# First norm and first queries and keys in tiles of 128 tokens, dummy matmuls in the last norm, and new step orders in a fused two-block transformer kernel

## The chip, the cores and the metric

One Trainium2 chip, all 8 of its cores. Each core works on two of the 16 sequences by itself; no core waits for another. The time of a run is that of its slowest core, in device microseconds. TensorE, VectorE, ScalarE, GpSimd and SyncE are the five engines of a core; the profile calls them PE, DVE, ACT, POOL and SP.

## What is computed

For each of 16 sequences of 256 tokens by 128 features (float32):

```python
h = layernorm(x) * (1 + ca) + sa                  # ca, sa, ga, cb, sb, gb from silu(c) @ wmod
x = x + ga * attention(h)                         # 16 heads, 8 wide keys, 64 wide values, causal
h = layernorm(x) * (1 + cb) + sb
x = x + gb * stack(h)                             # 2 layers, 8 heads of 64
# each layer of the stack: shift_token, q k v, l2norm of q and k, rotary, attention in a window of 64,
# y = y + o @ wo;  h = layernorm(shift_token(y)) * g + b;  y = y + (a * gelu(gate)) @ w2 + b2
```

There are thus four norms for each sequence: norm 0 ahead of the first attention, norm 1 ahead of the stack, norms 2 and 3 in its two layers.

## The kernel before, in words

Features lie on the 128 partitions and the tokens along the row. One sequence is one tile of 256 columns. The two sequences of a core (s = 0 and 1) go through the same stages, and their steps are interleaved on each engine so that one fills the waits of the other.

**The order is written out by hand.** Every engine has small generators, each a list of steps in a fixed order, and a string of letters in `ORDER` (lines 84 to 98) that says which generator runs its next step; `follow` (line 101) plays it. On PE: `s` scores of four causal heads or of a local group, `t` transposes of one head's probabilities (L435), `v` probabilities by values (L455 causal, L475 local), `a` and `b` the rest of sequence 0 and of sequence 1. On ACT: `e` the exponentials of a head (L633, L641), `k` evacuations of transposes, `c` evacuations of contexts, `a` and `b`. On DVE: `m` the masked maxima (L791, L806), `k` evacuations (L826), `r` reciprocals of the sums, `c` contexts (L844), `x` and `y` the rotary steps (L927 and the helper at L272), `a` and `b`. On POOL: `n` the normalisation of probabilities (L347, L353), `a` and `b` the scaling of keys (L363), `l` tables. An engine executes its instructions in the order issued, so a waiting instruction holds all behind it; between engines there are only semaphores.

**A norm** (`ln`) is spread over three engines: PE multiplies by a centring matrix (L484), ACT squares (L666), PE takes the mean (L489), ACT takes Ln (L669) and Exp with scale -0.5 (L671) to get 1/sqrt, DVE multiplies (L850) and applies scale and shift (L858). Norm 0 of sequence 0 is the start of the program. Its centred values and means stand in two PSUM banks, D0[0] and D1[0]; then one matmul for the queries and one for the keys (L506) fill the same two banks, ACT writes four masked copies of the queries (L678), DVE copies the keys (L873), the scores of the first four heads follow (L404), and DVE's masked maxima on them (L791) release the first exponentials (L633).

**Dummy matmuls.** `warm(n)` (L378 to L382) issues n bf16 matmuls of 128 by 256 on a tile of ones; their result is never read. `WARM = [16, 4, 14]`: 16 at the very start, 4 between centring and mean of the first norm, 14 behind its mean and the first two modulation products (L387).

**Function tables of ScalarE.** A table set with Ln and Exp is loaded at the start (L619). Gelu (L730) lies in another set and gets its load in front of it. After the three Gelus of a layer comes a step of its own that loads the Ln and Exp set again (L732). If an Ln or Exp is issued while that set is not the one loaded, a load is put in front of it automatically. The last steps of ScalarE's order before, written out: both norm steps of sequence 0's norm 3, sequence 0's Gelus, the two steps of sequence 1's norm 3 (square; Ln and Exp), sequence 1's Gelus, the reload step of sequence 0, that of sequence 1.

**The end.** The last MLP of sequence 1 uses four banks (`mlp_places`): L600 its first products, L730 the Gelus, L957 gate times value, L606 its second product, L964 the result, then the store (L321).

Of the kernel before, what the change touches and what calls it, by code (L numbers as in the profile page):

```python
# [22 lines left out]
ALU = mybir.AluOpType  # L23
# [26 lines left out]
WARM = [16, 4, 14]  # L50
# [28 lines left out]
def evac_by_vector(i):  # L79
# [6 lines left out]
        "aaaasaaasaatstbtbttvbtbstbtbtvtstbtbtstvtaaataatvtstaaatatvtstattvtatatabtbaatvatbatbavsbbbbababtsbb"  # L86
        "btbvtbbatbabvsbbaasatatvtabtabvabbaaabbaaabababbbbaabbabsbabbabstbtsbbvtsattvtaaatvatabvbabbabbaaabb"
        "bbabb"),
    "act": (
        "aaaaaaeeeaeeekabebeekecbbbbeeekebeeecebkeeeeckceeeakeeceaeekeeaaakacaacaaaaceababebbebbebbbbbbbbeeae"  # L90
        "aeaabbaaaaabbaaaabbabbbbeaabbebebebbeeeeaaabbbab"),
    "dve": (
        "aaammmmarammmmrrakkmkbmmrmkbrmkmkmrmbkrmkmmkmbrmrkmkmkrmrkmkrakmmmrkmkrmkmmakrrkakaaaakaxxxakxakxxxm"
        "xbrmbmmrbbkbrkbcbrkbyybyybkyyyycmmarmrkmrkarckkcaaababaaaaaxbbbxabaxxabbbxxxbbmxyybyrbmybmrmkyyyykrm"
        "mrckrmkrmkrckrakckacbaaabbabbbab"),
    "pool": (
        "nnnlnnnnlnnnlnnlnnnnaaaannnbbnbbnnnnaaaabbnbbnnnnnnn"),
# [54 lines left out]
def build(nc, xT_in, wmod_in, qk_in, wv_in, wo_a_in, wqkv_in, qks_in, wo_l_in, w1_in, w2_in, cols_in,  # L152
          masks_in, lnmats_in, tables_in, out):
    with ExitStack() as ctx:
# [106 lines left out]
        N_KZ = 1  # L261
# [40 lines left out]
        def at(s, n):  # L302

            return (D0[s if n else 0], D1[s if n else 0])
# [67 lines left out]
        def _(pe):  # L372
# [21 lines left out]
            def scores():  # L394
                for c in range(NQ):
                    s, g = c * QUAD // HA, c % QG
                    need("qz", s, g + 1)
                    need("kz", s, 1)
                    if c:
                        pe.wait_ge(maxed, c * QUAD)  # L400
                    for t, keys, cols in ((0, slice(0, P), slice(0, P)), (1, slice(0, T), slice(P, P + T))):
                        for j in range(QUAD):
                            rows = slice(j * ROWS, (j + 1) * ROWS)
                            last = mm(banks[j][:, cols], qzc[s][rows, g, t * P:(t + 1) * P], kc[s][rows, keys], start=True, stop=True)  # L404
# [76 lines left out]
            def ln(s, n, src):  # L481

                xc, var = at(s, n)
                mm(xc[:, 0:T], centre, src, start=True, stop=True).then_inc(S["ln_xc"][s], 1)  # L484
# [3 lines left out]
                need("ln_sq", s, n + 1)  # L488
                mm(var[:, 0:T], mean, sq[s][:], start=True, stop=True).then_inc(S["ln_var"][s], 1)  # L489
                if (s, n) == (0, 0):  # L490
# [3 lines left out]
                    warm(WARM[2])  # L494
                yield

            def start(s):
# [5 lines left out]
                need("ln_h", s, 1)  # L503
                pe.wait_ge(L["w_qk"], 16)
                for a, bank in enumerate((D1[0], D0[0])):
# [525 lines left out]
```

## Time and profile before

| | us |
|---|---|
| median of 3 runs | 180.15 (180.03 to 180.41) |
| the profiled execution, its own time | 180.14 |
| its slowest core (1), first to last instruction | 178.3 |
| all eight cores | 175.9 to 178.3 |
| PE busy, of the slowest core | 154.9 (87%) |
| DVE busy | 130.3 (73%) |
| ACT busy | 127.6 (72%) |
| POOL busy | 55.9 (31%) |

How to read it: the span is the time between a core's first and last instruction; 180.14 is 1.84 us more, for what lies around it. Busy shares are means over the whole program. A row of the timeline gives start, length, engine, line, what is written from what, and how many instructions are merged; in brackets stands how long the engine was idle before it and what ended that.

### The profile page before, as it was taken

Reading aid. Unit: us, or ns where it says so; the run is one execution under the profiler, and the core shown is the slowest. Engines: PE = TensorE matmul, PEld = TensorE weight load, DVE = VectorE, ACT = ScalarE, POOL = GpSimd, SP = SyncE. Lnnn points to the kernel's source line nnn. Section 1 sums busy time; section 2 is a strip of 40 time slices with the busy share of each in tenths; the row PEclk is TensorE's granted clock in tenths of the full one; section 3 lists DMA queues with packets and bytes.
Section 4 is the critical chain, followed back from the end, with each engine's and each line's share of the span. In section 5 each row is a group of like instructions: output and inputs, shape, how many; then the busy total and the mean of one; then the engine's idle time right before and its main releaser. Section 6 shows DMA issues by size and latency. Waiting matters only on the chain.

```text
span 178.3 us, 3844 instructions; the slowest of 8 cores (175.9 to 178.3 us)
## 1 busy us (share of the span) xinstructions
PE 154.9 (87%) x1278; PEld 105.7 (59%) x1278; DVE 130.3 (73%) x494; ACT 127.6 (72%) x403; POOL 55.9 (31%) x82
## 2 busy tenths in 40 slices
PE   7988889999998999976979679897997597998593
PEld 5753565567664558852667468553664486875382
DVE  1349688775779599768899885566999999875343
ACT  3259799993799874669934967389778979526923
POOL 0003845765853622113520440002132525600000
PEclk9999999999999999999999999999999999999969
DMA  5999800000000002000020000000200200000001
GB/s 136 242 312 322 291 16 0 0 4 0 0 6 0 0 2 64 0 4 2 0 59 4 0 0 4 0 0 2 61 0 4 59 4 0 4 0 2 0 0 59
DMA packets 3251, 7.39 MB, mean 41 GB/s; under 512 B 544, under 2 KB 1696, under 8 KB 3104
## 3 DMA queue, kind: packets, MB, share of 16 engines
q1 hardware_dynamic: 2800, 6.63, 12.4%
q10 hardware_dynamic: 432, 0.53, 1.3%
q8 instruction: 10, 0.16, 0.4%
q14 instruction: 9, 0.07, 0.1%
HBM read 5.84 MB, written 0.26 MB: 34 GB/s over the span
## 4 chain that ended last, share of the span: by engine, by line
PE 59%; DVE 22%; ACT 11%; issue 5%; POOL 1%; DVEq 0%
PE ps_t L435 10%; PE ps_d L539 7%; PE ps_v L455 7%; DVE prob_local L806 6%; PE ps_d L556 5%; PE ps_d L600 5%; PE ps_v L475 4%; DVE probT L826 4%; PE ps_s L404 3%; PE ps_v L382 2%; DVE rot L927 2%; PE ps_d L581 2%; PE ps_d L522 2%; PE ps_d L582 2%; DVE ss L896 2%
## 5 line engine op out<-in xcount | busy, mean ns | idle before, releaser
L347 POOL TENSOR_TENSOR prob_causal<-prob_causal,inv_causal 128x256 f32<-128x256 f32 (+1 forms) x32 | 25.6, 826 | 30.7 <-DVE inv_causal L833 30.7
L826 DVE COPY probT<-ps_t 128x384 f32<-128x384 f32 (+1 forms) x40 | 24.3, 607 | 10.0 <-PE ps_t L435 9.9
L633 ACT ACTIVATE prob_causal<-prob_causal,nmx_causal 128x128 f32<-128x128 f32 x64 | 28.3, 447 | 1.2 <-DVE nmx_causal L791 1.2
L353 POOL TENSOR_TENSOR prob_local<-prob_local,inv_local 128x512 f32<-128x512 f32 x16 | 16.6, 1039 | 32.4 <-DVE inv_local L837 32.4
L641 ACT ACTIVATE prob_local<-prob_local,nmx_local 128x128 f32<-128x128 f32 x64 | 24.9, 393 | 2.3 <-DVE nmx_local L806 2.0
L556 PE MATMUL ps_d<-w_qkv,hs 128*128 128x512 f32 x48 | 24.2, 606 | 1.6 <-DVE hs L857 0.9
L363 POOL TENSOR_TENSOR raw<-raw,rn 128x256 f32<-128x256 f32 x16 | 9.5, 612 | 36.2 <-DVE rn L914 36.2
L435 PE MATMUL ps_t<-tables,prob_causal 128*128 128x128 f32 x96 | 16.7, 282 | 2.8 <-DVE probT L826 2.8
L435 PEld LDWEIGHTS ps_t<-tables,prob_causal 128*128 128x128 f32 x96 | 10.5, 140 | 14.2 <-issue 11.6
L806 DVE CUSTOM_DVE_ANT_0 prob_local<-ps_s,masks,rn 128x128 f32<-128x128 f32 x64 | 18.3, 346 | 0.9 <-PE ps_s L420 0.7
L581 PE MATMUL ps_d<-tables,rot 128*128 128x128 f32 x64 | 15.0, 276 | 1.0 <-DVE rot L272 0.9
L582 PE MATMUL ps_d<-tables,rot 128*128 128x128 f32 x64 | 14.8, 272 | 0.0
L719 ACT ACTIVATE qkT<-ps_d 128x512 f32<-128x512 f32 x16 | 9.4, 595 | 7.3 <-PE ps_d L582 7.3
L435 PE MATMUL ps_t<-tables,prob_local 128*128 128x128 f32 x64 | 10.1, 280 | 4.8 <-DVE probT L826 4.3
L600 PE MATMUL ps_d<-hT,w 128*128 128x256 f32 x42 | 11.8, 402 | 2.8 <-DVE hT L858 1.7
L927 DVE TENSOR_TENSOR rot<-raw,table 128x512 f32<-128x512 f32 x16 | 12.1, 758 | 0.7 <-POOL raw L363 0.7
L633 ACT ACTIVATION_READ_ACCUMULATOR prob_causal<-prob_causal,nmx_causal 128x1 f32 x64 | 12.3, 193 | 0.0
L641 ACT ACTIVATION_READ_ACCUMULATOR prob_local<-prob_local,nmx_local 128x1 f32 x64 | 12.2, 191 | 0.0
L556 PEld LDWEIGHTS ps_d<-w_qkv,hs 128*128 128x128 f32 x48 | 8.0, 189 | 7.1 <-issue 3.3
L455 PE MATMUL ps_v<-probT,rot 128*64 128x256 f32 (+1 forms) x128 | 12.2, 332 | 0.0
L697 ACT ACTIVATE squares<-ps_d 128x512 f32<-128x512 f32 x16 | 9.6, 600 | 3.5 <-PE ps_d L556 3.2
L791 DVE CUSTOM_DVE_ANT_0 prob_causal<-ps_s,masks 128x128 f32<-128x128 f32 (+1 forms) x32 | 9.9, 353 | 2.8 <-PE ps_d L404 2.8
(112 smaller groups left out, 338.4 us busy)
## 6 DMA issues: line engine op xcount, KB each, us to landing
w_qkv<-in_wqkv SPq DMA_DIRECT2D x1, 1536.0 KB, 13.6
vl<-vl SPq DMA_DIRECT2D x8, 128.0 KB, 2.3
w<-in_w SPq DMA_DIRECT2D x1, 768.0 KB, 15.4
w_v<-in_wv SPq DMA_DIRECT2D x1, 512.0 KB, 7.4
w_oa<-in_wo_a SPq DMA_DIRECT2D x1, 512.0 KB, 9.4
w_ol<-in_wo_l SPq DMA_DIRECT2D x1, 512.0 KB, 15.0
w<-in_w SPq DMA_DIRECT2D x1, 384.0 KB, 15.8
tables<-in_tables SPq DMA_DIRECT2D x1, 320.0 KB, 7.9
```

Of the source, the lines that this page charges most:

```text
L347: last = nc.gpsimd.tensor_tensor(p, p, inv[0][:, two, t:t + 1].broadcast_to(p.shape), ALU.mult)
L353: nc.gpsimd.tensor_tensor(p, p, inv[1][:, i % NR[1], :].rearrange("p (w b) -> p w b", b=1).broadcast_to(p.shape), ALU.mult).then_inc(norme ...
L435: last = nc.tensor.transpose(ps_t[:, b * P:(b + 1) * P], prob[m][:, i % NR[m], b * P:(b + 1) * P], ident)
L455: last = mm(ps_v[j * DV:(j + 1) * DV, cols], V[s][:, t, v:v + DV], probT[0][:, (c * QUAD + h) % NPT[0], of], start=t == 0, stop=t == 1)
L556: return mm(bank[s], hs[s][:, t * P:(t + 1) * P], w_qkv[:, l, c * UW:(c + 1) * UW], start=True, stop=True)
L581: mm(DB[n % 2][s][:, cols], rot1[s][:, n, cols], ident, start=j == 0, stop=False, is_transpose=True)
L582: last = mm(DB[n % 2][s][:, cols], rot2[s][:, n, cols], ident, start=False, stop=j == HL // 2 - 1, is_transpose=True)
L600: last = mm(place, w_1[:, l, g, c * P:(c + 1) * P], hT[s][:], start=True, stop=True)
L633: A(p[:, cols], p[:, cols], ACT.Exp, scale=-1.0, bias=nmx[0][:, slot, t:t + 1], accum_out=sums[0][:, slot, t:t + 1]).then_inc(exped, 1)
L641: A(p[:, cols], p[:, cols], ACT.Exp, scale=-1.0, bias=nmx[1][:, slot, b:b + 1], accum_out=sums[1][:, slot, b:b + 1]).then_inc(exped, 1)
L806: last = V_.tensor_tensor_reduce(out=prob[1][:, slot, b * P:(b + 1) * P], in0=ps_s[:, j, p * T + t * P:p * T + (t + 1) * P], in1=mask_loca ...
L826: V_.tensor_copy(probT[m][:, i % NPT[m], :], ps_t[:, 0:n]).then_inc(kept, 1)
```

## The change

The first norm of sequence 0 is done in two pieces of 128 tokens, each with its own pair of banks, and so are its query and key products and the first query copy and the key copies; the first scores wait for the pieces they need. The keys' two pieces stand in ps_t and ps_v, so the second group of modulation products, which is written into ps_v, waits for the copies of the keys. `WARM` gets two more numbers for the last norm of sequence 1: 3 dummy matmuls between its centring and its mean, 12 behind the mean. The four order strings are new.

Written out, ScalarE's last steps are now: sequence 0's norm 3 in two steps, its Gelus, its reload step, then sequence 1's norm 3 in two steps, its Gelus, its reload step. On PE the first product of sequence 0's last MLP (two steps of it) now stands ahead of the last two steps of sequence 1's output projection, and all three of its steps ahead of sequence 1's last centring; before, one of them stood ahead of those and the third behind the mean. On DVE the last context copy but one now stands ahead of the last probability evacuation but one. In the middle, sequence 0's first MLP now comes ahead of the local attention of sequence 1 in that layer, and the maxima of that attention among and behind it.

```diff
@@ -47,7 +47,7 @@
 UW = INNER
 ROWS = QG * DK
 
-WARM = [16, 4, 14]
+WARM = [16, 2, 12, 3, 12]
 
 NSB = 2
 QUAD = 4
@@ -83,18 +83,18 @@
 
 ORDER = {
     "pe": (
-        "aaaasaaasaatstbtbttvbtbstbtbtvtstbtbtstvtaaataatvtstaaatatvtstattvtatatabtbaatvatbatbavsbbbbababtsbb"
-        "btbvtbbatbabvsbbaasatatvtabtabvabbaaabbaaabababbbbaabbabsbabbabstbtsbbvtsattvtaaatvatabvbabbabbaaabb"
+        "aaaasasaatstatatbtbtstvtbbtvtstbtbtvtbbtsataaatvaaatasatattstaatatvtaatvtabatbatbbtsatvtavsbbbbtbtbv"
+        "tbbatbbvabaabaabbaasbbaasaattaatvtabvbabbababaabbsbaabbbsbbbbbtbbbtsvtbbtsvataaatavatbbtavabbabbaabb"
         "bbabb"),
     "act": (
-        "aaaaaaeeeaeeekabebeekecbbbbeeekebeeecebkeeeeckceeeakeeceaeekeeaaakacaacaaaaceababebbebbebbbbbbbbeeae"
-        "aeaabbaaaaabbaaaabbabbbbeaabbebebebbeeeeaaabbbab"),
+        "aaaaaaeeeeeekaeeeaebkbeeecbbbkbeeecbkeebceeeekceeaeaekeeaaaaekceaaceaaaekaaecaecebbebbbbbbabbabbaabb"
+        "eeeeaaaaaababaaabbaaeebbbbbbebbbbeebbeeeaaaabbbb"),
     "dve": (
-        "aaammmmarammmmrrakkmkbmmrmkbrmkmkmrmbkrmkmmkmbrmrkmkmkrmrkmkrakmmmrkmkrmkmmakrrkakaaaakaxxxakxakxxxm"
-        "xbrmbmmrbbkbrkbcbrkbyybyybkyyyycmmarmrkmrkarckkcaaababaaaaaxbbbxabaxxabbbxxxbbmxyybyrbmybmrmkyyyykrm"
-        "mrckrmkrmkrckrakckacbaaabbabbbab"),
+        "aaammmmarmmmmrrakmmkrakmmrkmkbkmrmmbkrkmkmmrbmkrbkmmrkrmmakmmkrmkmarmkmrakaakmamxxrkaakaxxakxxrkmxkx"
+        "kmrmrbkmrkbrckbbbkbcbyabybyybayyyymamaarmmrkarrkakckaacaabxxxaaxbaxxxxmbbbmbrmrbbbmbbbyybyybkyrykmyr"
+        "ykrmckmrcmkakrrckakacbaabbbabbab"),
     "pool": (
-        "nnnlnnnnlnnnlnnlnnnnaaaannnbbnbbnnnnaaaabbnbbnnnnnnn"),
+        "nnnnnlnnlnnnnlnnnlanaanannnnbbbbnnnnaaaannbbbnbnnnnn"),
 }
 
 
@@ -299,9 +298,35 @@
 
             return c // 2 % NS, c // (2 * NS), c % 2
 
-        def at(s, n):
-
-            return (D0[s if n else 0], D1[s if n else 0])
+        def pieces(s, n):
+
+            return [slice(t * P, (t + 1) * P) for t in range(NT)] if (s, n) == (0, 0) else [slice(0, T)]
+
+        def upto(s, n, k=0):
+
+            return sum(len(pieces(s, m)) for m in range(n)) + k + 1
+
+        def at(s, n, k=0):
+
+            if (s, n) == (0, 0):
+                return (D0[k][:, 0:P], D1[k][:, 0:P])
+            return (D0[s if n else 0][:, 0:T], D1[s if n else 0][:, 0:T])
+
+        def queries_at(t):
+
+            return DB[t][0][:, 0:P]
+
+        def keys_at(t):
+
+            return (ps_t[:, 0:P], ps_v[:, T:T + P])[t]
+
+        def keys_done(s):
+
+            return 1 if s else NT
+
+        def queries_done(s, g, t):
+
+            return g + 1 if s else max(t + 1, g + NT * (g > 0))
 
         @block.sync
         def _(sp):
@@ -394,11 +419,12 @@
             def scores():
                 for c in range(NQ):
                     s, g = c * QUAD // HA, c % QG
-                    need("qz", s, g + 1)
-                    need("kz", s, 1)
                     if c:
                         pe.wait_ge(maxed, c * QUAD)
+                    need("ln_xn", s, upto(s, 0, len(pieces(s, 0)) - 1))
                     for t, keys, cols in ((0, slice(0, P), slice(0, P)), (1, slice(0, T), slice(P, P + T))):
+                        need("qz", s, queries_done(s, g, t))
+                        need("kz", s, 1 if s else t + 1)
                         for j in range(QUAD):
                             rows = slice(j * ROWS, (j + 1) * ROWS)
                             last = mm(banks[j][:, cols], qzc[s][rows, g, t * P:(t + 1) * P], kc[s][rows, keys], start=True, stop=True)
@@ -480,18 +506,23 @@
 
             def ln(s, n, src):
 
-                xc, var = at(s, n)
-                mm(xc[:, 0:T], centre, src, start=True, stop=True).then_inc(S["ln_xc"][s], 1)
+                for k, cols in enumerate(pieces(s, n)):
+                    mm(at(s, n, k)[0], centre, src[:, cols], start=True, stop=True).then_inc(S["ln_xc"][s], 1)
                 yield
                 if (s, n) == (0, 0):
                     warm(WARM[1])
-                need("ln_sq", s, n + 1)
-                mm(var[:, 0:T], mean, sq[s][:], start=True, stop=True).then_inc(S["ln_var"][s], 1)
+                elif s and n > DEPTH:
+                    warm(WARM[3])
+                for k, cols in enumerate(pieces(s, n)):
+                    need("ln_sq", s, upto(s, n, k))
+                    mm(at(s, n, k)[1], mean, sq[s][:, cols], start=True, stop=True).then_inc(S["ln_var"][s], 1)
                 if (s, n) == (0, 0):
                     pe.wait_ge(L["wmod_first"], 16)
                     pe.wait_ge(setup, 5)
                     modulation(mod_first, (0, 1))
                     warm(WARM[2])
+                elif s and n > DEPTH:
+                    warm(WARM[4])
                 yield
 
             def start(s):
@@ -500,21 +531,30 @@
                 pe.wait_ge(L["lnmats"], 16)
                 pe.wait_ge(L[f"xT{s}"], 16)
                 yield from ln(s, 0, xT[:, s, :])
-                need("ln_h", s, 1)
                 pe.wait_ge(L["w_qk"], 16)
-                for a, bank in enumerate((D1[0], D0[0])):
-                    mm(bank[:, 0:T], w_qk[:, a * P:(a + 1) * P], hT[s][:], start=True, stop=True
-                       ).then_inc(S["qk_ps"][s], 1)
-                    yield
+                if s:
+                    need("ln_h", s, upto(s, 0))
+                    for a, bank in enumerate((D1[0], D0[0])):
+                        mm(bank[:, 0:T], w_qk[:, a * P:(a + 1) * P], hT[s][:], start=True, stop=True
+                           ).then_inc(S["qk_ps"][s], 1)
+                        yield
+                else:
+                    pe.wait_ge(setup, MODS[0])
+                    for t, cols in enumerate(pieces(s, 0)):
+                        need("ln_h", s, upto(s, 0, t))
+                        mm(queries_at(t), w_qk[:, 0:P], hT[s][:, cols], start=True, stop=True).then_inc(S["qk_ps"][s], 1)
+                        mm(keys_at(t), w_qk[:, P:], hT[s][:, cols], start=True, stop=True).then_inc(S["qk_ps"][s], 1)
+                        yield
                 if s == 0:
                     pe.wait_ge(L["wmod_rest"], 16)
+                    need("kz", s, keys_done(s))
                     modulation(mod_rest, range(2, 6))
                     yield
 
             def values(s):
                 pe.wait_ge(L["w_v"], 16)
-                need("qz", s, QG)
-                need("kz", s, N_KZ)
+                need("qz", s, queries_done(s, QG - 1, 0))
+                need("kz", s, keys_done(s))
                 for t in range(NT):
                     if t:
                         need("v_sb", s, 2 * t)
@@ -661,18 +701,29 @@
                     yield
 
             def ln(s, n):
-                xc, var = at(s, n)
-                need("ln_xc", s, n + 1)
-                A(sq[s][:], xc[:, 0:T], ACT.Square).then_inc(S["ln_sq"][s], 1)
-                yield
-                need("ln_var", s, n + 1)
-                A(rstd[s][:], var[:, 0:T], ACT.Ln, bias=bias[:, 0:1]).then_inc(S["ln_log"][s], 1)
-                need("ln_log", s, n + 1)
-                A(rstd[s][:], rstd[s][:], ACT.Exp, scale=-0.5).then_inc(S["ln_rstd"][s], 1)
+                for k, cols in enumerate(pieces(s, n)):
+                    need("ln_xc", s, upto(s, n, k))
+                    A(sq[s][:, cols], at(s, n, k)[0], ACT.Square).then_inc(S["ln_sq"][s], 1)
+                yield
+                for k, cols in enumerate(pieces(s, n)):
+                    need("ln_var", s, upto(s, n, k))
+                    A(rstd[s][:, cols], at(s, n, k)[1], ACT.Ln, bias=bias[:, 0:1]).then_inc(S["ln_log"][s], 1)
+                    need("ln_log", s, upto(s, n, k))
+                    A(rstd[s][:, cols], rstd[s][:, cols], ACT.Exp, scale=-0.5).then_inc(S["ln_rstd"][s], 1)
                 yield
 
             def start(s):
                 yield from ln(s, 0)
+                if s == 0:
+                    for t, cols in enumerate(pieces(s, 0)):
+                        need("qk_ps", s, 2 * t + 1)
+                        A(qzc[s][:, 0, cols], queries_at(t), ACT.Copy, scale=head_q[:, 0:1]).then_inc(S["qz"][s], 1)
+                    yield
+                    for g in range(1, QG):
+                        A(qzc[s][:, g, :].rearrange("p (a t) -> p a t", t=P), ps_d[:, 0, :, 0:P], ACT.Copy, scale=head_q[:, g:g + 1]
+                          ).then_inc(S["qz"][s], 1)
+                        yield
+                    return
                 need("qk_ps", s, 1)
                 for g in range(QG):
                     A(qzc[s][:, g, :], D1[0][:, 0:T], ACT.Copy, scale=head_q[:, g:g + 1]).then_inc(S["qz"][s], 1)
@@ -846,16 +897,17 @@
 
 
             def ln(s, n, g, b, shifted=False):
-                need("ln_rstd", s, n + 1)
-                V_.tensor_tensor(xn[s][:], at(s, n)[0][:, 0:T], rstd[s][:], ALU.mult).then_inc(S["ln_xn"][s], 1)
-                need("ln_xn", s, n + 1)
-                h = D // 2
-                if shifted:
-
-                    for dst, src, c in ((hs[s][0:h, :], xn[s][0:h, :], slice(0, h)),
-                                        (hs[s][h:D, 1:T], xn[s][h:D, 0:T - 1], slice(h, D))):
-                        V_.tensor_scalar(dst, src, g[c], b[c], ALU.mult, ALU.add).then_inc(S["sh"][s], 1)
-                V_.tensor_scalar(hT[s][:], xn[s][:], g, b, ALU.mult, ALU.add).then_inc(S["ln_h"][s], 1)
+                for k, cols in enumerate(pieces(s, n)):
+                    need("ln_rstd", s, upto(s, n, k))
+                    V_.tensor_tensor(xn[s][:, cols], at(s, n, k)[0], rstd[s][:, cols], ALU.mult).then_inc(S["ln_xn"][s], 1)
+                    need("ln_xn", s, upto(s, n, k))
+                    h = D // 2
+                    if shifted:
+
+                        for dst, src, c in ((hs[s][0:h, :], xn[s][0:h, :], slice(0, h)),
+                                            (hs[s][h:D, 1:T], xn[s][h:D, 0:T - 1], slice(h, D))):
+                            V_.tensor_scalar(dst, src, g[c], b[c], ALU.mult, ALU.add).then_inc(S["sh"][s], 1)
+                    V_.tensor_scalar(hT[s][:, cols], xn[s][:, cols], g, b, ALU.mult, ALU.add).then_inc(S["ln_h"][s], 1)
                 yield
 
             def shift(s, src):
@@ -869,8 +921,13 @@
                     shift_and_scale()
                     yield
                 yield from ln(s, 0, mods[:, 1, s:s + 1], mods[:, 0, s:s + 1])
-                need("qk_ps", s, 2)
-                V_.tensor_copy(kc[s], D0[0][:, 0:T]).then_inc(S["kz"][s], 1)
+                if s:
+                    need("qk_ps", s, 2)
+                    V_.tensor_copy(kc[s], D0[0][:, 0:T]).then_inc(S["kz"][s], 1)
+                else:
+                    for t, cols in enumerate(pieces(s, 0)):
+                        need("qk_ps", s, 2 * t + 2)
+                        V_.tensor_copy(kc[s][:, cols], keys_at(t)).then_inc(S["kz"][s], 1)
                 yield
                 if s == 0:
                     others()
```

## Rows read from the trace of the kernel before

**Rows 1.** Cores: span and mean granted TensorE clock of each.

```profile
core 1: 178.3 us, clock 0.990
core 2: 176.9 us, clock 1.000
...
core 6: 178.3 us, clock 0.990
```

**Rows 2.** Stretches of core 1: busy time by engine, granted clock (PEclk), DMA.

```profile
20.00:40.00 20.00, 18.42 (x151) 10.91 (x151) 15.77 (x77) 19.28 (x75) 12.70 (x20) 1.00 0.10 37
...
105.00:115.00 10.00, 9.53 (x68) 7.45 (x65) 6.14 (x14) 4.41 (x7) 1.04 (x1) 1.00 0.01 2
```

**Rows 3.** Timeline of core 1, first norm to first exponentials: start, length, what.

```profile
7.00 0.48 ACT L669 ACTIVATE rstd<-ps_d,bias 128x256 f32<-128x256 f32 x1 [0.87 <-PE ps_d L489]
...
7.16 1.69 PE L382 MATMUL ps_v<-ones 128*128 128x256 bf16 x14
...
7.60 0.16 DVE L766 COPY mods<-ps_t 128x2 f32<-128x2 f32 x1
...
8.48 0.41 DVE L858 TENSOR_SCALAR hT<-xn,mods 128x256 f32<-128x256 f32 x1
...
8.95 1.13 PE L506 MATMUL ps_d<-hT,w_qk 128*128 128x256 f32 x4
9.69 1.57 ACT L678 ACTIVATE raw<-ps_d,lnmats 128x256 f32<-128x256 f32 x4 [1.77 <-PE ps_d L506]
10.12 0.42 DVE L873 COPY raw<-ps_d 128x256 f32<-128x256 f32 x1 [1.22 <-PE ps_d L506]
...
10.99 0.41 PE L404 MATMUL ps_s<-raw 32*128 32x256 f32 x2
...
11.81 0.29 DVE L791 CUSTOM_DVE_ANT_0 prob_causal<-ps_s,masks 128x128 f32<-128x128 f32 x1 [1.26 <-PE ps_d L404]
...
12.02 0.42 DVE L791 CUSTOM_DVE_ANT_0 prob_causal<-ps_s,masks 128x256 f32<-128x256 f32 x1
...
12.48 0.40 ACT L633 ACTIVATE prob_causal<-prob_causal,nmx_causal 128x128 f32<-128x128 f32 x1 [1.22 <-DVE nmx_causal L791]
...
12.89 0.49 ACT L633 ACTIVATE prob_causal<-prob_causal,nmx_causal 128x256 f32<-128x256 f32 x1
```

**Rows 4.** Timeline of core 1, both sequences' last norms.

```profile
157.21 0.39 ACT L666 ACTIVATE sq<-ps_d 128x256 f32<-128x256 f32 x1 [3.13 <-PE ps_d L484]
...
159.41 0.42 DVE L850 TENSOR_TENSOR xn<-ps_d,rstd 128x256 f32<-128x256 f32 x1 [0.90 <-ACT rstd L671]
...
160.20 0.68 DVE L844 COPY ctxT<-ps_v 128x512 f32<-128x512 f32 x1
...
163.24 1.21 ACT L730 ACTIVATE rot<-ps_d,cols 128x256 f32<-128x256 f32 x3 [0.40 <-PE ps_d L600]
...
164.32 0.39 ACT L666 ACTIVATE sq<-ps_d 128x256 f32<-128x256 f32 x1
...
164.74 1.28 ACT L669 ACT_TABLE_LOAD   x1
...
166.52 1.28 ACT L671 ACT_TABLE_LOAD   x1
...
168.34 0.42 DVE L850 TENSOR_TENSOR xn<-ps_d,rstd 128x256 f32<-128x256 f32 x1 [1.48 <-ACT rstd L671]
...
175.71 0.48 DVE L964 SCALAR_TENSOR_TENSOR xn<-ps_t,mods,rstd 128x256 f32<-128x256 f32 x1 [0.40 <-PE ps_t L606]
```

**Rows 5.** Stretches of core 1 at the end.

```profile
168.00:169.00 1.00, 0.00 (x0) 0.00 (x0) 0.63 (x2) 0.98 (x2) 0.00 (x0) 1.00 0.00 0
...
171.00:172.00 1.00, 1.00 (x4) 0.73 (x4) 0.00 (x0) 0.33 (x1) 0.00 (x0) 0.50 0.00 0
```

**Rows 6.** Timeline of core 2, VectorE, the same two steps.

```profile
168.58 0.42 DVE L850 TENSOR_TENSOR xn<-ps_d,rstd 128x256 f32<-128x256 f32 x1 [1.48 <-ACT rstd L671]
...
174.26 0.48 DVE L964 SCALAR_TENSOR_TENSOR xn<-ps_t,mods,rstd 128x256 f32<-128x256 f32 x1 [0.40 <-PE ps_t L606]
```

More of the change, by code:

```diff
@@ L260, in build @@
         S = {n: [sem(f"{n}{s}") for s in range(NS)] for n in names}
-        N_KZ = 1
         MODS = (7, 7 + 6)
@@ L591, in mlp @@
                 yield from ln(s, 2 + l, hs[s][:])
-                need("ln_h", s, 3 + l)
+                need("ln_h", s, upto(s, 2 + l))
                 pe.wait_ge(L["w_1"], 16)
```

## The prediction

> **What bounds the kernel now.** I read the list of cores first, then the busy times by stretch, then the timeline at the two ends, where one sequence has no partner to fill its waits.
>
> The list of cores shows two groups: cores 1 and 6 take 178.3 us at a mean clock of 0.990, core 2 takes 176.9 us at 1.000 [rows 1]; no core at 1.000 or 0.998 takes longer than that. So the time is set by cores that lose clock somewhere. The stretches say where: on core 1 TensorE does nothing from 168 to 169 us and is at half clock, the 1.2 GHz level, from 171 to 172 [rows 5]. Between the last norm's multiplication and the last result core 1 takes 175.71 - 168.34 = 7.37 us [rows 4], core 2, at full clock, 174.26 - 168.58 = 5.68 us [rows 6]. The fall costs 1.69 us.
>
> In the middle no engine is alone the bound. From 20 to 40 us ScalarE is busy 19.28 of 20; from 105 to 115 ScalarE only 4.41 and VectorE 6.14 of 10 [rows 2].
>
> At the start everything is one chain: norm, queries and keys, key copy at 10.12, scores, first maximum at 11.81, first exponential at 12.48 [rows 3]. ScalarE, which then has exponentials without a gap, sets the pace behind it, so what the chain gains should be kept.
>
> In the last norm of sequence 1 ScalarE loads a table at 164.74 and another at 166.52, 1.28 us each: the square is at 164.32, the multiplication on VectorE at 168.34, 4.02 us later. For sequence 0 the same two are at 157.21 and 159.41, 2.20 us apart [rows 4].
>
> **The change, part by part.**
>
> (1) The start. A half-width step costs more than half: VectorE's maximum takes 0.29 us for 128 columns and 0.42 for 256, ScalarE's exponential 0.40 and 0.49 [rows 3]. So a halved VectorE step of 0.42 is taken as 0.28 and ScalarE saves 0.09 of its duration. Ln and Exp of both pieces take 4 steps; the first pair starts about 0.5 us earlier, since it needs only half of the centring, square and mean, and the second ends at about the old 7.9 us (Ln at 7.00 for 0.48, then Exp for about as long). The modulation values are ready at 7.60 + 0.16 = 7.76, as before. Four VectorE steps of 0.28 with 0.04 between them end at 9.02; the old one ended at 8.48 + 0.41 = 8.89 [rows 3]: 0.13 later. The old four product instructions took 1.13; the last piece has two, about 0.43 less, so 0.70, ending at 9.02 + 0.06 + 0.70 = 9.78 where it was 8.95 + 1.13 = 10.08. The key copy then runs from 9.82 to 10.10 in place of 10.12 to 10.54. Only the second tile's scores are behind it: the first pair of them ran at 10.99 for 0.41 and the second ended some 0.2 later, 0.63 us, so from 10.2 to 10.83, and the maximum follows 0.19 later, at 11.02 in place of 11.81. That is 0.79; I take 0.7, as ScalarE has two query copies for one. Bounds: 0.9 if the halves cost nothing more, and 0.2 lost if two more steps on each engine come out fully exposed. Fewer dummy matmuls (2 for 4, 12 for 14) remove what could hold the mean and the first queries, and nothing else waits for them. The modulation products now wait for the key copies, but they already stood behind scores that need them: nothing. The second score group is now ahead of the first values, so PE waits there for four maxima; covered, as ScalarE has four heads of exponentials (0.40 + 0.49 us each) from them. Were that cover gone, the price is the wait: four maxima of 0.29 + 0.42, 2.8 us, less the modulation products and the lead of the first, about 1.5.
>
> The Trainium skill, "VectorE: DVE Perf Modes", section on the TRN2 errata, says small operands pay a fixed latency each and advises tiles of at least 512 elements; by it the halving speaks against itself. The rows (0.29 for half of what takes 0.42) agree that there is a fixed part.
>
> (2) The tables. Sequence 0's reload step now stands ahead of sequence 1's square. One load in place of two, and it runs while sequence 1's projection, residual and shift are still under way: sequence 0's Gelus ran at 163.24 because the product they need stood behind the projection that waits for the context copy at 160.20 [rows 4]; in the new order that product is ahead of it, so they can start some 2 us earlier, and the load behind them (Gelus 1.2, load 1.28) ends before the shifted input is centred. Then square to multiplication is 2.20, not 4.02: 1.8 us gained. Two shifts of the neighbours cancel: the context copy ahead of the second last evacuation costs 0.6 (0.68 less overlap), the projection that no longer stands behind the MLP's products gives about 0.6. Bounds: 0.5, if the load starts only where the square was (164.32 + 1.28, then 2.20, against 4.02), and 2.8 if the copy costs nothing.
>
> The Trainium skill, "ScalarE: Activation LUTs", section on what ACT_TABLE_LOAD costs, adds a drain of about 1.38 us to each switch, 2.66 in all. Here the Ln follows the load at 166.03, 1.29 after 164.74, so the trace shows the load alone. By the page the same step would give up to 2.8 more for two drains.
>
> (3) The dummy matmuls of the last norm. Three lie where PE waits for the square, twelve where it waits for Ln, Exp and VectorE, about 2.2 us in all, two of them filled before by other products. Fourteen of the first norm took 1.69 us [rows 3], 0.12 each, so 12 take 1.4; two second products of sequence 0 follow (0.9, from 1.13 for two products with their latency), 2.3 together: level with the moment the next input is ready, so at most 0.3 lost. The gain is the fall of the clock that doesn't come: on core 1 1.69 us [rows 4, 6]. The kernel's time then goes by cores such as core 2, at 176.9 [rows 1], so 178.3 - 176.9 = 1.4 is gained. Bounds: 0.3 lost, 1.7 gained.
>
> (4) The new orders elsewhere. The work is the same; only its gaps can change. The rows bound it by what a stretch leaves idle: VectorE idles 3.9 us of 105 to 115 [rows 2], where sequence 0's MLP and sequence 1's projection were alone. The new order puts the maxima of sequence 1's local attention next to that MLP; nearly all of the idle, 3.7 us, is the best end. The worst end, short of the rival below, is a second stretch like this for ScalarE, which idles 5.6 us in it: half, 2.8 us lost. I take 0.5 gained, near nothing, as the old orders kept TensorE busy 18.42 of the 20 us from 20 to 40 and 9.53 of 10 from 105 to 115 [rows 2].
>
> **The sum.** 180.14 - 0.7 - 1.8 - 1.4 - 0.5 = 175.7 us. The profiled execution's 180.14 stands 0.01 under the median of the runs, so it is 175.7 for the median too.
>
> **Rivals.**
>
> *The clock falls all the same* (15%). PE still waits for the square and for the second Gelus; dummy matmuls of 1.6 us may not hold the clock on every core, and the slowest counts. For: three cores of eight lose it today, at an idle stretch that others have as well. Against: the fall comes behind an empty 168 to 169 [rows 5], and that is what gets filled. 175.7 + 1.4 = 177.1.
>
> *The halves save nothing* (10%). The fixed part of each step, on three engines, eats what the overlap gives: 175.7 + 0.7 = 176.4.
>
> *The middle gains much* (10%). VectorE's idle time of 105 to 115 is filled, 3.7 for the 0.5 taken: 175.7 - 3.2 = 172.5. For: the work to fill it stands next to it now. Against: what is moved there was cover elsewhere.
>
> *The Gelus in the middle block* (8%, the one that ends slower). In the new ScalarE order sequence 0's first Gelus with both loads, 1.28 + 1.21 + 1.28 = 3.8 us, stand between the second and third query-key evacuation of sequence 1's first layer, and sequence 1's between those of sequence 0's second layer. Before, the first pair stood behind all of those evacuations and the second among sequence 0's projections. If what stands behind them is urgent, PE has no scores, VectorE no maxima: twice 3.8 is 7.5 lost, 175.7 + 7.5 = 183.2. Against: PE and VectorE have the other sequence's work there. It ends slower once more than 4.4 + 0.4 us of the 7.5 is exposed.
>
> **How the numbers follow.** The forecast has 57%: 175.7, its own range 174.4 to 177.2. About 0.2%, 0.36 us, is what a measurement can tell from no change. Faster by more needs under 179.8; all cases but the Gelus' give it, 92%, and of their 8% I count 3 points as within 0.2% and 5 as slower. The range leaves out the rival that ends slower and the far half of the one at 172.5, some 13%: 173.2 to 178.0, the top for a lost clock with a table load that stays half exposed.
>
> **What would show it.** Right: the first maximum near 11.1 us; one table load between sequence 0's and sequence 1's last Gelus beside the one for the latter, and 2.2 us from square to multiplication; 5.7 us from there to the last result on every core, with the clock at 1.00; all cores within 1.5 us. The square of sequence 0's last norm, 157.21 before [rows 4], tells what start and middle gave together: near 156. Wrong: a clock of 0.5 behind the last norm, a load at L669 or L671, new PE or VectorE gaps around the Gelus at 80 to 125 us.

## The result and the profile after

The changed kernel takes 177.91 us, the median of 4 runs (177.80 to 177.93), against 180.14 us (180.03 to 180.41): a ratio of 0.988, with a 95% interval of 0.986 to 0.991. It is 2.23 us faster, where 4.45 were forecast. The direction was right; the size was half. In some executions, of whichever kernel, all cores of one die run at a lower clock (195.11 us in one of the four of the kernel with both pauses filled, below); the ratios leave these out, and the medians, which keep them, would move by at most 0.03 us.

The list of cores of the changed kernel (span, mean granted clock):

```profile
core 0: 176.1 us, clock 0.971
core 1: 171.3 us, clock 1.000
core 2: 171.7 us, clock 1.000
core 3: 176.1 us, clock 0.970
core 4: 175.3 us, clock 0.981
core 5: 172.0 us, clock 1.000
core 6: 175.1 us, clock 0.981
core 7: 171.9 us, clock 1.000
```

Four cores take 171.3 to 172.0 us, better than was forecast for the slowest (175.7 less the 1.84 around the span is 173.9). The other four take 175.1 to 176.1, and theirs are the clocks below 1. This is one execution; in the other three 7, 5 and 7 of the eight cores have a clock below 0.995, and the time is the same within 0.13 us. Before, what separated the slowest cores from the rest was one fall of the clock at the end [rows 1, 5]. It is not there now; core 0 is at half clock elsewhere. Stretches of core 0, in the columns of [rows 2] (stretch, length; busy time and count of PE, PEld, DVE, ACT, POOL; granted clock; DMA share, GB/s):

```profile
12.00:14.00 2.00, 0.92 (x12) 0.92 (x16) 1.83 (x14) 2.00 (x10) 0.00 (x0) 0.58 0.98 301
14.00:16.00 2.00, 2.00 (x10) 0.83 (x7) 1.47 (x11) 1.51 (x9) 1.60 (x2) 0.50 0.95 324
...
18.00:20.00 2.00, 2.00 (x21) 1.09 (x20) 0.69 (x1) 0.87 (x3) 2.00 (x3) 0.71 0.93 296
...
106.00:108.00 2.00, 0.89 (x5) 0.72 (x6) 1.66 (x5) 2.00 (x12) 1.20 (x2) 0.97 0.00 0
108.00:110.00 2.00, 2.00 (x3) 0.67 (x2) 0.77 (x2) 0.56 (x3) 1.88 (x2) 0.50 0.00 0
110.00:112.00 2.00, 2.00 (x14) 1.13 (x14) 0.86 (x2) 1.38 (x4) 0.00 (x0) 0.67 0.03 8
```

There are two falls: from about 12.3 us to past 18 (the stretch of 12 to 14 has a mean clock of 0.58), and at 108 to 111. Core 3 falls at about the same two places; on cores 4 and 6 the first fall begins only at about 14 us, so it can come behind the pause as well as in it. The timeline of core 0 shows what TensorE did ahead of the first:

```profile
7.65 0.34 DVE L910 TENSOR_SCALAR hT<-xn,mods 128x128 f32<-128x128 f32 x1
...
10.71 0.29 DVE L842 CUSTOM_DVE_ANT_0 prob_causal<-ps_s,masks 128x128 f32<-128x128 f32 x1 [1.04 <-PE ps_d L430]
...
13.08 0.58 PE L430 MATMUL ps_s<-raw 32*128 32x128 f32 x2 [1.56 <-DVE nmx_causal L842]
```

```profile
14.68 3.78 PE L562 MATMUL ps_d<-w_v,hT 128*128 128x512 f32 x4
```

The first maximum is at 10.71, against 11.81 on core 1 before [rows 3]. The cores differ by more than a microsecond here, so the mean of the eight is the better number: 10.75 against 11.57, 0.82 earlier. After the modulation products TensorE has nothing for 1.56 us: its next instruction is a score of the second group, which waits for the four maxima. Behind it two value products of 512 columns (four instructions in the trace) take 3.78 us. On core 1, after the same wait:

```profile
12.39 0.38 PE L430 MATMUL ps_s<-raw 32*128 32x128 f32 x2 [1.56 <-DVE nmx_causal L842]
...
13.26 1.98 PE L562 MATMUL ps_d<-w_v,hT 128*128 128x512 f32 x4
```

```profile
12.00:14.00 2.00, 1.61 (x18) 1.02 (x19) 1.79 (x12) 2.00 (x10) 0.28 (x1) 1.00 1.01 326
```

The same pause of 1.56 us ends here in full clock, and the value matmuls take 1.98. So a pause is not a price by itself; it is an opening for a fall that comes on some cores and not on others, and the kernel's time is that of the slowest core.

Ahead of the second fall TensorE has two pauses, 0.69 and 1.67 us, each in front of a transpose that waits for POOL, and then two query-key products of 512 columns:

```profile
104.79 0.65 PE L461 MATMUL ps_t<-tables,prob_local 128*128 128x128 f32 x4 [0.69 <-POOL prob_local L378]
107.11 0.66 PE L461 MATMUL ps_t<-tables,prob_local 128*128 128x128 f32 x4 [1.67 <-POOL prob_local L378]
107.60 3.53 PE L596 MATMUL ps_d<-w_qkv,hs 128*128 128x512 f32 x4
```

On core 1 the same two pauses end in full clock and the same products take 1.98 us.

The last norm, timeline of core 0:

```profile
164.10 1.28 ACT L783 ACT_TABLE_LOAD   x1
...
165.60 0.38 ACT L706 ACTIVATE sq<-ps_d 128x256 f32<-128x256 f32 x1 [0.22 <-PE ps_d L510]
...
167.80 0.42 DVE L902 TENSOR_TENSOR xn<-ps_d,rstd 128x256 f32<-128x256 f32 x1 [2.08 <-ACT rstd L712]
...
173.48 0.48 DVE L1021 SCALAR_TENSOR_TENSOR xn<-ps_t,mods,rstd 128x256 f32<-128x256 f32 x1 [0.40 <-PE ps_t L646]
```

One load (164.10) where there were two; 2.20 us from square to multiplication where there were 4.02 [rows 4]; 5.68 from there to the last result, that of core 2 before [rows 6]. The square of sequence 0's last norm, named in the prediction as the mark of what start and middle gave, is at 155.79 on core 0, near the 156 that was forecast, but this is luck: on the four full-clock cores it is at 150.96 to 151.66, and core 0 has lost the rest in its two falls.

### The profile page after: what moved, and what is told of

The parts are those of the page before. It is cut to its first block, busy times and chain, and to the rows that moved or that the text cites. A ratio compares the mean times of both kernels' runs of the same rounds, so it can differ in the third digit from the quotient of the medians.

```text
span 176.1 us, 3904 instructions; the slowest of 8 cores (171.3 to 176.1 us)
## 1 busy us (share of the span) xinstructions
PE 160.1 (91%) x1297; PEld 108.5 (62%) x1297; DVE 131.2 (74%) x497; ACT 127.2 (72%) x406; POOL 56.6 (32%) x82
## 4 chain that ended last, share of the span: by engine, by line
PE 68%; DVE 17%; ACT 10%; issue 2%; POOL 1%; DVEq 0%; ACTq 0%; POOLq 0%
PE ps_d L596 10%; PE ps_t L461 9%; PE ps_v L481 7%; PE ps_d L579 6%; PE ps_d L640 4%; PE ps_s L430 4%; PE ps_d L562 4%; PE ps_v L501 4%; PE ps_v L407 4%; ACT prob_local L681 3%; PE ps_d L621 2%; PE ps_d L510 2%; DVE prob_local L857 2%; PE ps_d L622 2%; PE ps_d L518 2%
## 5 line engine op out<-in xcount | busy, mean ns | idle before, releaser
L378 POOL TENSOR_TENSOR prob_local<-prob_local,inv_local 128x512 f32<-128x512 f32 x16 | 17.2, 1084 | 34.9 <-DVE inv_local L888 34.9
L596 PE MATMUL ps_d<-w_qkv,hs 128*128 128x512 f32 x48 | 25.8, 644 | 0.8 <-ACT raw L749 0.5
L461 PEld LDWEIGHTS ps_t<-tables,prob_causal 128*128 128x128 f32 x96 | 11.0, 143 | 12.0 <-issue 10.8
L953 DVE TENSOR_REDUCE ss<-squares 128x8 f32<-128x512 f32 x16 | 10.8, 680 | 2.6 <-ACT squares L748 2.4
L673 ACT ACTIVATION_READ_ACCUMULATOR prob_causal<-prob_causal,nmx_causal 128x1 f32 x64 | 12.3, 192 | 0.0
L640 PE MATMUL ps_d<-hT,w 128*128 128x256 f32 x42 | 11.1, 394 | 0.7 <-ACT rot L781 0.4
## 6 DMA issues: line engine op xcount, KB each, us to landing
w<-in_w SPq DMA_DIRECT2D x1, 768.0 KB, 15.9
```

The source lines that it names most:

```text
L378: nc.gpsimd.tensor_tensor(p, p, inv[1][:, i % NR[1], :].rearrange("p (w b) -> p w b", b=1).broadcast_to(p.shape), ALU.mult).then_inc(norme ...
L461: last = nc.tensor.transpose(ps_t[:, b * P:(b + 1) * P], prob[m][:, i % NR[m], b * P:(b + 1) * P], ident)
L596: return mm(bank[s], hs[s][:, t * P:(t + 1) * P], w_qkv[:, l, c * UW:(c + 1) * UW], start=True, stop=True)
L640: last = mm(place, w_1[:, l, g, c * P:(c + 1) * P], hT[s][:], start=True, stop=True)
L673: A(p[:, cols], p[:, cols], ACT.Exp, scale=-1.0, bias=nmx[0][:, slot, t:t + 1], accum_out=sums[0][:, slot, t:t + 1]).then_inc(exped, 1)
```

## Experiments

Each kernel ran beside the kernel before on its chip, whose median in the three batches was 180.13, 180.12 and 180.04; differences between kernels of different batches are no surer than these agree. "Dummies" are the matmuls of `warm`.

**Where the clock falls.** Four kernels in one batch, all made from the changed one. First, one of the two value products back ahead of the second score group. The expectation says "the first two value products", and the name says "values first", but the order moves one letter: a single product (two instructions in the trace), where the kernel before had both there:

```diff
-        "aaaasasaatstatatbtbtstvtbbtvtstbtbtvtbbtsataaatvaaatasatattstaatatvtaatvtabatbatbbtsatvtavsbbbbtbtbv"
+        "aaaasaasatstatatbtbtstvtbbtvtstbtbtvtbbtsataaatvaaatasatattstaatatvtaatvtabatbatbbtsatvtavsbbbbtbtbv"
```

> The changed kernel, but the first two value products stand ahead of the second score group again on TensorE. Theory A (the wait of 1.56 us for the maxima ahead of the second score group lets the clock of some cores fall at 12 to 13 us, and that costs them about 3 us in the stretch up to 19.5 us): the half-clock stretch at 12 to 20 us is gone on all cores; the second fall, at 106 to 111 us, is another gap and may stay on some cores, which then are 1 to 1.5 us behind; the time is 174.8 to 176.0, against 177.9. Theory B (which cores lose the clock is set by when they start and not by this gap): three or four cores still show half clock at 12 to 20 us, time 177.5 to 178.3.

Measured: 175.99 us (175.96 to 176.01), ratio 0.977 (0.975 to 0.978). Stretches of core 2:

```profile
12.00:14.00 2.00, 1.41 (x14) 0.58 (x17) 1.90 (x16) 2.00 (x11) 0.00 (x0) 1.00 1.00 274
14.00:16.00 2.00, 1.51 (x14) 0.35 (x6) 1.90 (x15) 2.00 (x10) 1.15 (x2) 1.00 1.00 338
...
106.00:108.00 2.00, 2.00 (x3) 0.68 (x2) 0.77 (x2) 0.49 (x2) 1.85 (x2) 0.50 0.00 0
```

TensorE of the same core:

```profile
11.82 1.10 PE L562 MATMUL ps_d<-w_v,hT 128*128 128x512 f32 x2
13.52 0.38 PE L430 MATMUL ps_s<-raw 32*128 32x128 f32 x2 [0.59 <-DVE nmx_causal L842]
```

The one product takes the pause from 1.56 to 0.59 us. The time is at the upper end of theory A's range. The first stretch at half clock is gone on all eight cores. Two cores take 171.7 and 171.9 and are at full clock; the other six, at 0.989 to 0.990, take 173.7 to 174.2, and core 2 shows why: the second fall stayed. It costs such a core about 2, not 1 to 1.5; the kernel's time loses less by it (1.50, below), as at full clock throughout the slowest core takes 172.7.

Second, the order left alone and the pause filled (`warm` gets a second argument, the place that the dummies write):

```diff
                 for c in range(NQ):
                     s, g = c * QUAD // HA, c % QG
+                    if c == 1:
+                        need("qz", 0, queries_done(0, QG - 1, 0))
+                        warm(14, D0[0][:, T:2 * T])
                     if c:
                         pe.wait_ge(maxed, c * QUAD)
```

> The changed kernel with 14 dummy matmuls in the first gap (ahead of the second score group's wait, in an idle half of a bank), the order left as it is. Theory A (the idle stretch itself, not the order, lets the clock fall): no half clock at 12 to 20 us on any core, time 174.8 to 176.0, as with the values first. Theory B (the values' later place costs the time): like the changed kernel on its undisturbed cores plus the delay, 177.5 to 178.3.

Measured: 175.99 us (175.95 to 176.12), to the hundredth the time of the reordered one, and again no core is at half clock from 8 to 104 us. So the later place of the values costs nothing by itself; the clock does.

Third, the second pause filled, ahead of the waits of transposes 36 and 37 (counted from 0):

```diff
+                    if i in (36, 37):
+                        warm(6 if i == 36 else 13)
                     pe.wait_ge(normed, norms_done(i + 1))
```

> The changed kernel with 6 and 13 dummy matmuls in the second gap (ahead of the waits of the 37th and 38th transposes, 103 to 107 us). Theory A (two falls, each with its own gap): the stretch at 106 to 111 us is at full clock on all cores, the first fall stays; the time is 176.3 to 177.2. Rival: the second fall is a late effect of the first fall's delay and dummies there change nothing, 177.5 to 178.3.

Measured: 176.46 us (176.38 to 176.48), in the range of theory A. Stretches of core 5, its slowest:

```profile
14.00:16.00 2.00, 2.00 (x10) 0.83 (x7) 1.48 (x11) 1.52 (x9) 1.56 (x2) 0.50 0.94 299
...
106.00:108.00 2.00, 1.76 (x15) 1.32 (x14) 1.87 (x8) 2.00 (x11) 1.04 (x1) 1.00 0.00 0
108.00:110.00 2.00, 2.00 (x8) 0.99 (x7) 1.16 (x3) 1.26 (x5) 1.95 (x2) 1.00 0.04 8
```

The second fall is gone on all cores, the first stays on seven: two separate places.

Fourth, both:

> Both gaps filled with dummy matmuls. Theory A: all eight cores at full clock from 6 us on, spans 171.3 to 172.2, the time 173.2 to 174.3. If a third weak place exists, one or more cores still show a stretch at half clock and the time is above 175.

Measured: 174.49 us, ratio 0.968 (0.966 to 0.970), every core at 1.000. It is 0.2 above the expected range. TensorE of core 1:

```profile
11.92 1.69 PE L407 MATMUL ps_d<-ones 128*128 128x256 bf16 x14
13.62 0.38 PE L433 MATMUL ps_s<-raw 32*128 32x128 f32 x2
...
14.48 1.98 PE L567 MATMUL ps_d<-w_v,hT 128*128 128x512 f32 x4
```

Spans of its slowest and its fastest core:

```profile
core 1: 172.7 us, clock 1.000
...
core 7: 171.7 us, clock 1.000
```

Fourteen dummies (1.69 us) stand where the pause was, the score still starts 2.37 us behind the first maximum, as on core 0 of the changed kernel, and the value products take 1.98. Against the changed kernel, filling both is worth 177.91 - 174.49 = 3.42 us: 1.97 for the first fall (176.46 against 174.49), 1.50 for the second (175.99 against 174.49).

**What each other part is worth,** with both pauses filled as a base at full clock. One value product first and the second pause filled:

> Values ahead of the second score group and 19 dummy matmuls in the second gap. Theory (each of the two gaps costs by the clock alone): full clock on all cores, 174.0 to 174.8, the same as with both gaps filled by dummies (174.49). If the first products' order matters by itself, it differs from 174.49 by more than 0.4.

Measured: 174.46 us. Either cure of the first pause does.

Without the dummies of the last norm:

```diff
-WARM = [16, 2, 12, 3, 12]
+WARM = [16, 2, 12, 0, 0]
```

> Both gaps filled, but the 3 and 12 dummy matmuls of the last norm taken away. Theory (they save a fall of the clock at the end, on core 1 of the kernel before 1.69 us): some cores show half clock within 3 us of the last norm's multiplication and their spans are 1.5 to 2 us longer than the others', the time is 175.8 to 176.5. Rival (with the single table load TensorE's pause is short enough by itself): no fall, and the time is 174.2 to 174.6.

Measured: 174.53 us, cores at 0.999 and 1.000: the rival. TensorE of its slowest core:

```profile
165.19 1.13 PE L645 MATMUL ps_d<-hT,w 128*128 128x256 f32 x4 [1.13 <-DVE hT L915]
```

On core 1 of the kernel before the same pause was 1.66 us:

```profile
169.27 1.18 PE L600 MATMUL ps_d<-hT,w 128*128 128x256 f32 x4 [1.66 <-DVE hT L858]
```

It is 1.13 now, and no core fell. In the new order, with its one load, the last dummies save nothing (174.53 against 174.49). That it is the shorter pause which keeps the clock is likely, not shown.

The first norm whole (kernel before with the new orders, both fillings and the last dummies; its start keeps the 4 and 14 dummies):

> The first norm, queries and keys whole, as in the kernel before, with the new orders, both gaps filled and the dummies of the last norm. Theory (the pieces bring the first maximum forward by 1.1 us, and ScalarE's exponentials keep that to the end): 175.3 to 175.9 against 174.49. Rival (the pieces' gain is taken up by later waits): 174.4 to 174.9.

Measured: 175.20 us (175.08 to 175.30), between the two ranges. The pieces, with their shorter runs of dummies, are worth 0.71. The first maxima of the latest cores are at 11.25 with pieces and 11.99 without, 0.74 apart, so nearly all of it lasts to the end.

The two loads put back (sequence 1's last norm ahead of sequence 0's reload step):

```diff
-        "eeeeaaaaaababaaabbaaeebbbbbbebbbbeebbeeeaaaabbbb"),
+        "eeeeaaaaaababaaabbaaeebbbbbbebbbbeebbeeeaaabbbab"),
```

> Both gaps filled, new orders, but ScalarE's last steps as before (two automatic loads between the square and the multiplication of the last norm). Prediction's term: 1.8 us lost against 174.49, so 176.1 to 176.5, with 4.0 us from square to multiplication. If the Gelus being earlier in the new order already gives most of it, the loss is under 1 us, 174.9 to 175.4.

Measured: 176.08 us (175.78 to 176.19), 0.02 under the expected range: 1.59 lost. Timeline of core 4:

```profile
161.98 0.38 ACT L711 ACTIVATE sq<-ps_d 128x256 f32<-128x256 f32 x1 [1.52 <-PE ps_d L515]
162.38 1.28 ACT L715 ACT_TABLE_LOAD   x1
...
163.68 0.47 ACT L715 ACTIVATE rstd<-ps_d,bias 128x256 f32<-128x256 f32 x1
...
164.17 1.28 ACT L717 ACT_TABLE_LOAD   x1
...
165.98 0.42 DVE L907 TENSOR_TENSOR xn<-ps_d,rstd 128x256 f32<-128x256 f32 x1 [3.88 <-ACT rstd L717]
```

From square to multiplication it takes 4.00 us again. The Ln starts 1.30 after the load before it. The Trainium skill, "ScalarE: Activation LUTs", section on what ACT_TABLE_LOAD costs, adds a drain of about 1.38 us for every switch; this trace does not agree, neither here nor in the time: the two loads, partly hidden, cost 1.59 together.

**Single parts on the kernel before.** The old order strings in the changed kernel:

> The changed kernel with the four old order strings: pieces and dummies only. Theory: the start gains 1.1, the dummies end the fall behind the last norm (1.4 to 1.7), two table loads stay and there are no new gaps; 177.3 to 178.0. Rival (the idle stretch around the two table loads is too long for 12 dummies): cores with half clock at the end and 178.7 to 179.3.

Measured: 178.08 us (177.93 to 178.16), 0.08 above the expected range, every core at 0.998 or 1.000. The falls come with the new orders. Against the kernel before with the last dummies alone (178.65, below) the pieces give 0.57 here, not the 1.1 that was expected.

The new orders alone, in the kernel before:

> The kernel before with the four new order strings and nothing else (4 and 14 dummies at the start, none in the last norm). Theory (the orders open both gaps, whatever the norm's pieces do): half clock at about 13 to 20 us and 107 to 111 us on some cores, as in the changed kernel, no fall at the end (one table load), 177.9 + 0.7 for the missing pieces: 178.2 to 179.0. If the gaps need the pieces, full clock and 175.2 to 175.8.

Measured: 179.53 us (179.03 to 179.70), 0.53 above the range. In the profiled execution all eight cores are below full clock (0.970 to 0.980), in the other six seven or eight. Stretches of core 6, its slowest:

```profile
14.00:16.00 2.00, 1.54 (x16) 0.97 (x16) 1.41 (x9) 2.00 (x10) 0.31 (x1) 0.50 0.99 332
...
110.00:112.00 2.00, 2.00 (x3) 0.66 (x3) 0.68 (x2) 1.09 (x2) 1.22 (x2) 0.50 0.00 0
```

Its pauses there are 1.65 and 1.66 us. So neither the pauses nor the falls need the pieces. Against the changed kernel it is 1.62 us slower, and the pieces explain only 0.71 of it, the missing last dummies next to nothing; some 0.9 stays open. How many cores fall varies from kernel to kernel and from execution to execution; why, these runs don't tell.

The last dummies alone:

```diff
-WARM = [16, 4, 14]
+WARM = [16, 4, 14, 3, 12]
...
+                elif s and n > DEPTH:
+                    warm(WARM[3])
                 need("ln_sq", s, n + 1)
...
+                elif s and n > DEPTH:
+                    warm(WARM[4])
                 yield
```

> The kernel before with the 3 and 12 dummy matmuls in its last norm and nothing else. Theory (they alone prevent the fall of the clock at the end): all cores at full clock and 178.4 to 178.9, since core 2 of the kernel before, at full clock, took 176.9 of 178.3. Rival (the two loads leave too long a pause): some cores still fall, 179.8 to 180.3.

Measured: 178.65 us (178.50 to 178.85), ratio 0.992 (0.990 to 0.994), every core at 0.998 or more: 1.4 gained. TensorE of core 4:

```profile
165.68 1.47 PE L382 MATMUL ps_v<-ones 128*128 128x256 bf16 x12
...
169.64 1.13 PE L604 MATMUL ps_d<-hT,w 128*128 128x256 f32 x4 [0.34 <-DVE hT L862]
```

With the old order, then, they do what the prediction took them for, 1.4 us. The kernel before shows the same price without any change: in one of its eight executions beside the first batch no core fell (all at 0.998 or more), and it took 178.70 us, where the other seven took 180.04 to 180.37.

One letter of ScalarE's old order moved, so that the reload step stands ahead of the square:

```diff
-        "aeaabbaaaaabbaaaabbabbbbeaabbebebebbeeeeaaabbbab"),
+        "aeaabbaaaaabbaaaabbabbbbeaabbebebebbeeeeaaaabbbb"),
```

> The kernel before with one letter moved in ScalarE's order: sequence 0's reload step ahead of sequence 1's last norm. Theory (one load of 1.28 us in place of two, but behind the same Gelus): the square comes 1.28 us later, the multiplication 0.54 earlier, so TensorE's pause ahead of the last products shrinks by 0.5. If that is enough to keep the clock: 177.8 to 178.4. If not: 179.4 to 179.8.

Measured: 179.66 us (179.53 to 179.97), ratio 0.998 (0.997 to 0.999). The time is in the range, the reason is not. Timeline of core 5:

```profile
164.29 1.28 ACT L732 ACT_TABLE_LOAD   x1
...
165.59 0.38 ACT L666 ACTIVATE sq<-ps_d 128x256 f32<-128x256 f32 x1
...
166.02 1.22 PE L489 MATMUL ps_d<-sq,lnmats 128*128 128x256 f32 x2 [2.00 <-ACT sq L666]
...
167.04 1.91 PE L600 MATMUL ps_d<-hT,w 128*128 128x256 f32 x4
...
168.99 0.48 DVE L957 SCALAR_TENSOR_TENSOR rot<-ps_d,cols,rot 128x256 f32<-128x256 f32 x1 [4.12 <-PE ps_d L600]
169.39 0.41 DVE L850 TENSOR_TENSOR xn<-ps_d,rstd 128x256 f32<-128x256 f32 x1
```

The square is 1.27 us later than on core 1 before, as expected, but the multiplication is not earlier: it stands 3.80 behind the square. TensorE's long pause moved from behind the mean to ahead of it (2.00 us), the clock falls there, and the next products (L600 at 167.04, two of 128 by 256) take 1.91 us. VectorE has a gate product (L957) that needs them ahead of the multiplication in its order. In the old order around it the single load gained 0.38 us, in the new one 1.59; how much of the difference is the clock and how much the order was not taken apart.

## Why the prediction was wrong, point by point

- **Direction: right.** Of the four gains, the start and the tables are there as forecast, the last dummies only in the old order, and the orders elsewhere as a remainder.
- **Term 1, the start, 0.7: right,** 0.71 measured (first norm whole, at full clock). VectorE's half steps cost about what was taken where they read PSUM (0.29); the half shift-and-scale (L910), which reads SBUF, took 0.34 for a whole one of 0.41, where the prediction had taken 0.28 from the maxima, which read PSUM. The first maximum came 0.82 earlier in the mean of the cores, where the sum of the chain gave 0.79.
- **The step that failed is in term 1: the second score group ahead of the values, "covered".** The wait was priced right, 1.56 us for "about 1.5", and called free because ScalarE had exponentials. It delayed no exponential: on core 1 ScalarE has them without a gap from 10.71 to past 15.9 us, and filling the pause or shortening it by the order came to the same time. But it gave the clock an opening, and two long value products stood behind it. Price: 1.97 us.
- **The same omission in term 4.** A second pause, while two transposes wait for POOL and ScalarE has the exponentials of eight local heads in a row, opened a fall at 108 us: 1.50 us. The term said "only its gaps can change" and priced the gaps by idle time, not by the clock. The rival "the clock falls all the same" looked only at the last norm, at 1.4 us; that its 177.1 lies nearer to 177.91 than the forecast is luck, as its fall did not come and the two falls elsewhere cost 3.42.
- **Term 2, the tables, 1.8: nearly right,** 1.59 by the two loads put back, with 2.20 and 4.00 us from square to multiplication.
- **Term 3, the dummies of the last norm, 1.4: right where priced,** 1.4 alone on the kernel before. In the new order they are worth 0.04: the clock holds without them, so this gain belongs to the new steps around the load as much, and the two terms are not independent.
- **Term 4, the orders elsewhere, 0.5: too small.** At full clock the whole change is worth 180.14 - 174.49 = 5.65; less 0.71, 1.59 and 1.4 that leaves 1.95 for the orders, worked out as a remainder. A second way round agrees: from the pieces and dummies in the old order to all parts at full clock it is 178.08 - 174.49 = 3.59, less 1.59 for the tables 2.00. Where it comes from was not taken apart.
- **Sum:** 0.71 + 1.59 + 1.4 + 1.95 - 3.42 = 2.23. That it meets the measured gain proves nothing, since the 1.95 is a remainder; what is measured by itself are the other four. The forecast of 4.45 had no term for a clock that falls where it did not fall before.
- **The rival of the Gelus in the middle block** did not come: with both pauses filled the orders gain. One of the prediction's own signs of being wrong, a new TensorE gap between 80 and 125 us, did: the second pause, though its price is the clock's and it waits for POOL. Another sign of being right failed: the cores are not within 1.5 us but 4.8 apart.

A version that beats both kernels came out: the changed one with both pauses filled, 174.49 us, or with one value product first and the second pause filled, 174.46; 3.2% and 3.1% under the kernel before, with intervals of 0.966 to 0.970 and 0.968 to 0.971.

## What to carry to other kernels

A wait of TensorE that delays nothing can still have a price: if half clock follows on any one core, the products behind it take nearly twice as long (3.78 for 1.98 us here), and the slowest core is the time. So list TensorE's pauses in a new order beside its critical path, look at the granted clock of every core and not only at the profiled one, and try dummy matmuls, or work that is ready, in pauses like the two of 1.56 and 1.67 us here, with long products behind them. Not every pause needs it: one of 1.13 us cost no core its clock. Where cores differ, the full-clock cores tell what the change is worth, the others what the clock takes back.

## What was not expected of the hardware

- The same pause of 1.56 us ended in half clock on core 0 and not on core 1 of the same run. With one value product first, six of eight cores fell at the second pause in the profiled execution and two did not. In the changed kernel's four executions 4, 7, 5 and 7 cores fell. The start does not decide it alone: cores 3 and 5 of the profiled one both had their first maximum at 10.76 us, and core 3 fell and core 5 didn't.
- A short bridge is enough: 14 dummies (1.69 us) in one place, 6 and 13 in the other, kept all eight cores at 1.000.
- The fall moves with the pause: with one load moved ahead of a square in the old order, the pair of products at 167.04 took 1.91 us; the pair at 169.64 of the kernel with the last dummies alone, at full clock, took 1.13.
